# Sort stage of a graph kernel: each edge's destination term fetched by POOL from a node table in DRAM in place of its lookup on TensorE and VectorE

## The chip, the cores and the metric

The kernel runs on one core of a Trainium2 chip. The time is the device time of one execution in microseconds (us). The core has a matrix engine (TensorE; PE in the rows, with its weight loads as PEld), a vector engine (VectorE, DVE), a scalar engine (ScalarE, ACT), GpSimd (POOL) and SyncE (SP). They run side by side and wait for each other by semaphores. DMA transfers are issued by SP and ACT, and by POOL where the rows are chosen by an index (indirect transfers: gathers and scatters).

## The reference, cut to what matters

50,000 nodes with 256 features, 25,000 edges from a source to a destination node. Two layers; the stage that is changed serves the first.

```python
h = relu(layernorm(x))
feat_align = concatenate([h[src], h[dst]], axis=-1)      # 25000 x 512
s = feat_align @ W_align.T + b_align                     # one score an edge
s = leaky_relu(bn_eval(s), 0.01)
e = exp(s - segment_max(s, src)[src])
attn = e / (segment_sum(e, src)[src] + 1e-8)
context = elu(segment_sum(attn * bn_eval(h[dst] @ W_att.T + b_att), src))
x = x + gru(context, h)                                  # then the second layer
```

`W_align` has two halves of 256 numbers. So the score of an edge is a number of its source node plus a number of its destination node. The kernel calls these numbers terms.

## The kernel before, in words

The kernel is a chain of phases with a barrier between two of them. Four matter here.

- `edges_phase` loads the edges, 128 partitions x 196, and makes the parts of each key (`hi`, `lo`, `hi2`, `lo2`). `pay` holds what is later sorted.
- `norm_phase` normalises the rows in 98 groups of 512. At its end PE has the two terms of every node in `dots`. They are copied to `by_group` (L1254), turned, and copied to `terms`, 128 x 392 x 2 (L1259).
- `sort_phase` finds for each edge its place in two orders, by source (l = 0) and by destination (l = 1), and sends the edge's three numbers to its place by source.
- `sorted_phase` loads the sorted list.

`sort_phase` works through 49 groups of 4 steps. A step takes one column of 128 edges, with k = 0 to 3. For each list l in a step:

- PE adds the edges to a histogram in PSUM (L1041), ACT copies the histogram to `run` (L1084).
- PE looks up, by a one-hot matrix of the low part of the key (`ohlT`), the rows of the tables `run` and `coarse` (L1048). Each table has 2 x 392 columns: the first 196 of each half give the place, the other 196 hold the terms. That makes 4 matmuls of 392 columns for a list and step. Tables and weights are of type fp32r, written `ONE_PASS` in the code.
- DVE picks the edge's own column from each row with a one-hot of the high part: `before` (L952) for the place, `value` (L957) for the term. A third operation, `inside` (L945), counts equal keys in the same step; it reads `keyrow` in PSUM, which PE writes one step ahead (L1024). `keyrow` has one buffer: PE writes step k+1 only once DVE has finished `inside` of step k.
- DVE also builds the one-hots of the group two ahead (L930, L932): four operations after each of the steps 1 and 2, eight after step 3. PE turns them (L1013) after steps 1 and 2, and ACT copies them out (L1069).

At the end of a group DVE adds up places and terms (L979, L980, L983). POOL waits for that and issues 4 indirect scatters (L1094). Every 7 groups a span ends, and DVE and PE carry the histogram over to a new base (`end_span`, `begin_span`, `seed`).

The order on each engine is the order in which the code is written. There is no scheduler. The queue of POOL is strictly in order too.

## Time and profile before

| | us |
|---|---|
| median of 3 runs | 5610.51 |
| lowest, highest | 5608.29, 5615.41 |
| the profiled execution's own time | 5615.59 |
| its span | 5613.8 |
| PE busy over the span | 5085.9 (91%) |
| DVE busy | 4195.0 (75%) |
| ACT busy | 2852.0 (51%) |
| POOL busy | 2148.4 (38%) |

Busy time is the time in which an engine executes something. It is an average over phases with quite different limits. The sort stage lies between about 426 and 1045 us. A row of the timeline gives the start, the duration, the engine, the line of the kernel, what is written from what, and in brackets how long the engine was idle before it and what released it. Rows with xN are N instructions merged. Two successive starts tell more than a duration, since the engines overlap one instruction's end with the next one's start.

### The profile page before, as it was taken

The numbers are of one execution on the slowest core, as the hardware profiler recorded it, in microseconds if no ns is written. First come the engines' busy times: TensorE is split into PE (matmuls) and PEld (weight loads), VectorE is DVE, ScalarE is ACT, GpSimd is POOL, SyncE is SP. The second block draws the span as 40 slices with busy tenths as digits, with TensorE's granted clock in tenths as the row PEclk, the third lists the DMA queues.
The fourth block names the chain that finished last, engine by engine and source line by source line (L and its number), as shares of the span: only waits on it lengthen the run. The fifth ranks groups of instructions, "written<-read, shape, count | busy, mean of one in ns | idle before, by whom it ended". The sixth has DMA issues, their size and how long they took to land. (4 is left out here: it accounts for less than half of the span.)

```text
span 5613.8 us, 95309 instructions
## 1 busy us (share of the span) xinstructions
PE 5085.9 (91%) x25668; PEld 3924.1 (70%) x25668; DVE 4195.0 (75%) x11752; ACT 2852.0 (51%) x4672; POOL 2148.4 (38%) x2211
## 2 busy tenths in 40 slices
PE   6897888599799999999999988879979987999899
PEld 3456777488688888888888877734449976555677
DVE  7988989588677777777777774368879943666566
ACT  5773444244355555555555543435548743455343
POOL 2332333265244444444444436644420075544000
PEclk9998999799899999999999999989999999999999
DMA  7990000166444444444444428879979987998799
GB/s 300 398 400 3 2 3 2 51 212 214 161 139 139 141 139 140 140 139 141 138 142 138 143 98 267 290 272 341 329 257 343 315 296 261 310 306 293 316 419 389
DMA packets 446597, 1197.13 MB, mean 213 GB/s; under 512 B 75814, under 2 KB 131516, under 8 KB 446426
## 3 DMA queue, kind: packets, MB, share of 16 engines
q1 hardware_dynamic: 241984, 596.74, 31.6%
q10 hardware_dynamic: 112666, 410.19, 18.5%
q0 software_dynamic: 91776, 188.25, 10.9%
q8 instruction: 68, 1.11, 0.1%
q14 instruction: 103, 0.84, 0.0%
HBM read 674.21 MB, written 566.42 MB: 221 GB/s over the span
## 5 line engine op out<-in xcount | busy, mean ns | idle before, releaser
L1971 POOL DMA_INDIRECT gi_a<-raw,all_dst_last x392 | 411.2, 1049 | 449.7 <-DVE gi_sum L2082 380.6
L1563 POOL DMA_INDIRECT gru_c<-context,all_src_last x392 | 472.4, 1205 | 117.0 <-issue 105.8
L1691 ACT ACTIVATE gru_new<-gru_pre,gru_bias 128x512 f32<-128x512 f32 x196 | 142.0, 724 | 731.7 <-DVE gru_pre L1761 731.7
L1572 POOL TENSOR_TENSOR gru_rstd<-gru_rstd,all_minus_half 128x4 f32<-128x4 f32 x98 | 102.3, 1044 | 870.4 <-DVE gru_shift L1797 870.4
L2161 ACT ACTIVATE go_aT<-go_yt,all_coef 128x512 f32<-128x512 f32 x392 | 296.4, 803 | 269.4 <-DMA go_yt<-yT 236.2
L647 DVE TENSOR_SCALAR sg_same<-sg_keyrow,sg_ids 128x128 f32<-128x128 f32 x784 | 211.6, 343 | 276.2 <-PE sg_keyrow L600 276.2
L615 PE MATMUL sg_total<-sg_msg,sg_same 128*128 128x256 f32 x1568 | 370.2, 390 | 51.2 <-DMA sg_msg<-z,all_dst_otherT 21.1
L2197 PE MATMUL go_prod<-all_w2b,go_aT 128*128 128x256 f32 x1568 | 364.7, 387 | 32.7 <-ACT go_aT L2161 28.9
L664 ACT COPY sg_out<-sg_total 128x512 f32<-128x512 f32 x392 | 229.5, 585 | 306.9 <-PE sg_total L615 306.9
L615 PEld LDWEIGHTS sg_total<-sg_msg,sg_same 128*128 128x128 f32 x1568 | 294.8, 193 | 105.2 <-issue 52.1
L2197 PEld LDWEIGHTS go_prod<-all_w2b,go_aT 128*128 128x128 f32 x1568 | 292.4, 191 | 105.4 <-ACT go_aT L2161 56.8
L2225 DVE TENSOR_TENSOR go_lin<-go_prod,go_wide 128x512 f32<-128x512 f32 x392 | 261.1, 686 | 133.1 <-PE go_prod L2197 125.5
L1094 POOL DMA_INDIRECT src_sorted<-all_src_pay,srt_place x196 | 189.1, 965 | 433.7 <-DVE srt_place L983 388.6
L1986 PE MATMUL gi_prod<-gi_sumT,all_w2a 128*128 128x512 f32 x784 | 353.7, 594 | 0.0
L1986 PE MATMUL gi_prod<-gi_sumT,all_w1a 128*128 128x512 f32 x784 | 352.9, 593 | 0.0
L2064 DVE BATCH_NORM_STATS2 gi_stats_now<-gi_y 128x6 f32<-128x512 f32 x388 | 258.6, 687 | 103.7 <-ACT gi_y L2019 99.0
L575 POOL DMA_INDIRECT sg_msg<-z,all_dst_otherT x196 | 186.8, 953 | 386.2 <-POOLq L95 326.7
L2082 DVE SCALAR_TENSOR_TENSOR gi_sum<-gi_a,gi_has,gi_r 128x512 f32<-128x512 f32 x392 | 277.3, 749 | 64.5 <-issue 35.8
L1497 PEld LDWEIGHTS gi_turn<-all_ident,gi_sum 128*128 128x128 f32 x1568 | 178.6, 142 | 194.8 <-DVE gi_sum L2082 108.2
L1084 ACT CAST srt_run<-srt_hist 128x392 fp32r<-128x392 f32 x392 | 181.9, 492 | 210.3 <-PE srt_hist L1041 171.7
L57 DVE TENSOR_TENSOR gru_h_low<-gru_hT,gru_h_up 128x1024 fp32r<-128x1024 f32 x98 | 120.1, 1226 | 225.4 <-ACT gru_h_up L1664 223.1
L1497 PE MATMUL gi_turn<-all_ident,gi_sum 128*128 128x128 f32 x1568 | 211.0, 278 | 71.4 <-DVE gi_sum L2082 71.3
(393 smaller groups left out, 15166.6 us busy)
## 6 DMA issues: line engine op xcount, KB each, us to landing
raw<-sg_out SPq DMA_DIRECT2D x98, 1024.0 KB
yT<-gi_y ACTq DMA_DIRECT2D x196, 512.0 KB
go_yt<-yT SPq DMA_DIRECT2D x196, 512.0 KB
hT<-nrm_hT ACTq DMA_DIRECT2D x98, 512.0 KB
gru_hT<-hT SPq DMA_DIRECT2D x98, 512.0 KB
nrm_x<-in_x SPq DMA_DIRECT2D x97, 512.0 KB
h<-nrm_h ACTq DMA_DIRECT2D x97, 512.0 KB
gru_x<-in_x SPq DMA_DIRECT2D x97, 512.0 KB
```

The source lines that it names most:

```text
L615: ins = pe.matmul(total[k][:, j * D:(j + 1) * D], same[s][:, k, j, :], msg[s][:, k, :], start=True, stop=True)
L647: ins = dve.tensor_scalar(same[s][:, k, j, :], keyrow[at.slot(2)][:, k, :], ids[s][:, 2 * j, k:k + 1], None, ALU.is_equal)
L664: act.copy(out[s][:, k, :], total[k][:, :]).then_inc(s_out, 1)
L1497: ins = pe.transpose(bank[:, k * P:(k + 1) * P], src[:, k, c * P:(c + 1) * P], C.ident[:, :])
L1563: pool.indirect_dma_start(c4[g % 4][:, k, :], None, ctx_dram, bass.IndirectOffsetOnAxis(ap=edges.last[:, n:n + 1], axis=0)).then_inc(s_c[g ...
L1971: pool.indirect_dma_start(a4[at.slot(4)][:, 2 * j:2 * j + 2, :].rearrange("p k c -> p (k c)"), None, raw, bass.IndirectOffsetOnAxis(ap=edg ...
L1986: ins = pe.matmul(prod[s][o][:, :], w[:, k, o * P:(o + 1) * P], sumT[s][:, k, :], start=k == 0, stop=k == KC - 1)
L2064: dve.bn_stats(stats_now[at.slot(2)][:, o, :], y[s][:, o, :]).then_inc(s_mean, 1)
L2082: dve.scalar_tensor_tensor(out=sum4[s][:, 2 * j:2 * j + 2, :], in0=a4[s][:, 2 * j:2 * j + 2, :], scalar=has[:, bass.ds(2 * g + j, 1)], in1 ...
L2161: act.activation(aT[s][:, c, :], yt[at.slot(4)][:, c, :], ACT.Relu, bias=coef[:, 1, c:c + 1], scale=coef[:, 0, c:c + 1]).then_inc(s_aT, 1)
L2197: ins = pe.matmul(prod[s][j][:, k, :], aT[s][:, c, (2 * j + k) * P:(2 * j + k + 1) * P], w[:, c, :], start=c == 0, stop=c == KC - 1)
L2225: dve.tensor_tensor(lin[at.slot(2)][:, 2 * j:2 * j + 2, :], prod[at.slot(2)][j][:, :, :], wide[:, :, :], ALU.add).then_inc(s_lin, 1)
```

## The change

The term of an edge's destination no longer comes from the lookup.

- `norm_phase` writes the destination terms of all nodes to a table in DRAM, `dst_terms`, with two DMAs on SP. `terms` in SBUF keeps the source terms alone. SP waits until the DMAs have landed before the phase ends.
- `edges_phase` has one more DVE operation, which makes `term_row`, the row of each edge's destination in that table.
- In `sort_phase` the tables of list 1 lose their second half, so its lookups have 196 columns; those of list 0 keep 392. DVE has no `value` operation for list 1. The one for list 0 now stands behind both `before` operations.
- POOL issues 4 gathers a group into `dst_term`, two groups ahead: those of groups 0 and 1 at the start, and those of group g+2 behind the scatters of group g. DVE waits for them where it adds the two terms.

The core of the diff:

```diff
 def edges_phase
+                        link(dve.scalar_tensor_tensor(out=edges.term_row[:, :], in0=edges.hi[:, :], scalar=float(P), in1=edges.lo[:, :],
+                                                      op0=ALU.mult, op1=ALU.add))
 def norm_phase, SP
+                by_group_rows = dst_terms.rearrange("(g n) a -> g (n a)", n=ROWS)
+                for b in range(banks):
+                    n = min(HELD, NG - HELD * b)
+                    sync.wait_ge(s_held_out, b + 1)
+                    sync.dma_start(by_group_rows[HELD * b:HELD * b + n, :], by_group[b][1:2 * n:2, :]).then_inc(s_dst_terms, 16)
+                sync.wait_ge(s_dst_terms, 16 * banks)
 def norm_phase, DVE
-                        dve.tensor_copy(terms[:, :, :].rearrange("p (g k) j -> p g k j", k=T)[:, HELD * b:HELD * b + n, k, :],
-                                        turn[b][0][:, k * P:k * P + 2 * n].rearrange("p (g j) -> p g j", j=2)).then_inc(s_term, 1)
+                        dve.tensor_copy(terms[:, :].rearrange("p (g k) -> p g k", k=T)[:, HELD * b:HELD * b + n, k],
+                                        turn[b][0][:, k * P:k * P + 2 * n].rearrange("p (g j) -> p g j", j=2)[:, :, 0]).then_inc(s_term, 1)
 def sort_phase, tiles
-        run = [[sp.sb(f"run{l}{k}", [P, 2, 2 * HI], ONE_PASS) for k in range(2)] for l in range(2)]
-        coarse = [[sp.sb(f"coarse{l}{e}", [P, 2, 2 * HI], ONE_PASS) for e in range(2)] for l in range(2)]
+        LOOKED = (2 * HI, HI)
+        run, coarse = ([[sp.sb(f"{n}{l}{k}", [P, 2, LOOKED[l]], ONE_PASS) for k in range(2)] for l in range(2)]
+                       for n in ("run", "coarse"))
 def sort_phase, DVE at the start (was once for each list)
+                term = terms[:, :].rearrange("p (h c) -> p c h", c=2)
+                up, low = run[0][0][:, :, HI:], coarse[0][0][:, :, HI:]
+                link(dve.tensor_copy(up, term))
+                link(dve.tensor_tensor(low, term, up.bitcast(F32), ALU.subtract))
+                dve.tensor_copy(run[0][1][:, :, HI:], up.bitcast(F32)).then_inc(s_low, 1)
+                dve.tensor_copy(coarse[0][1][:, :, HI:], low.bitcast(F32)).then_inc(s_low, 1)
 def sort_phase, DVE in find
-                        if not first_group(n):
-                            dve.wait_ge(s_value[l], n)
-                        dve.scalar_tensor_tensor(out=waste[l][:, P + HI:], in0=look[l][k % 2][:, 1, :], scalar=1.0,
-                                                 in1=ohh[l][s][:, k, :], op0=ALU.mult, op1=ALU.mult,
-                                                 accum_out=value[l][:, k:k + 1]).then_inc(s_value[l], 1)
+                    if not first_group(n):
+                        dve.wait_ge(s_src_term, n)
+                    dve.scalar_tensor_tensor(out=waste[0][:, P + HI:], in0=look[0][k % 2][:, 1, :], scalar=1.0,
+                                             in1=ohh[0][s][:, k, :], op0=ALU.mult, op1=ALU.mult,
+                                             accum_out=src_term[:, k:k + 1]).then_inc(s_src_term, 1)
 def sort_phase, DVE at the end of a group
-                    dve.tensor_tensor(by_src.pay[:, bass.ds(T * g, T), 2], value[0][:, :], value[1][:, :], ALU.add).then_inc(s_place, 1)
+                    dve.wait_ge(s_dst_term[s], 16 * T * (u + 1))
+                    dve.tensor_tensor(by_src.pay[:, bass.ds(T * g, T), 2], src_term[:, :], dst_term[s][:, :], ALU.add).then_inc(s_place, 1)
 def sort_phase, PE in step
-                                pe.wait_ge(s_value[l], n - 1)
+                                pe.wait_ge(s_before[l], n - 1)
+                                if l == 0:
+                                    pe.wait_ge(s_src_term, n - 1)
 def sort_phase, POOL
+                def take_dst_terms(g):
+                    for k in range(T):
+                        n = T * g + k
+                        pool.indirect_dma_start(dst_term[g % 2][:, k:k + 1], None, dst_terms,
+                                                bass.IndirectOffsetOnAxis(ap=by_dst.term_row[:, n:n + 1], axis=0)
+                                                ).then_inc(s_dst_term[g % 2], 16)
+
+                for g in range(2):
+                    take_dst_terms(g)
                 for g in range(dm.EG):
                     pool.wait_ge(s_place, 3 * g + 3)
                     for k in range(T):
                         pool.indirect_dma_start(by_src.sorted, ...)
+                    if g + 2 < dm.EG:
+                        take_dst_terms(g + 2)
```

PE in step k = 1 of a group, before. The digits behind a name are the list and the buffer, so `look10` is list 1, `srt_turned` the turning of the next group's one-hots:

```order
L1041 MATMUL srt_hist0<-srt_ohh00,srt_ohl00 128x196 x2
L1048 MATMUL srt_look01<-srt_run01,srt_ohlT00 128x392 x2
L1048 MATMUL srt_look01<-srt_coarse00,srt_ohlT00 128x392 x2
L1041 MATMUL srt_hist1<-srt_ohh10,srt_ohl10 128x196 x2
L1048 MATMUL srt_look11<-srt_run11,srt_ohlT10 128x392 x2
L1048 MATMUL srt_look11<-srt_coarse10,srt_ohlT10 128x392 x2
L1024 MATMUL srt_keyrow<-all_ident,srt_keys00 128x128
L1024 MATMUL srt_keyrow<-all_ident,srt_keys10 128x128
L1013 MATMUL srt_turned<-all_ident_h,srt_ohl01 128x128 x8
```

And now:

```order
L1046 MATMUL srt_hist0<-srt_ohh00,srt_ohl00 128x196 x2
L1055 MATMUL srt_look01<-srt_run01,srt_ohlT00 128x392 x2
L1055 MATMUL srt_look01<-srt_coarse00,srt_ohlT00 128x392 x2
L1046 MATMUL srt_hist1<-srt_ohh10,srt_ohl10 128x196 x2
L1055 MATMUL srt_look11<-srt_run11,srt_ohlT10 128x196 x2
L1055 MATMUL srt_look11<-srt_coarse10,srt_ohlT10 128x196 x2
L1029 MATMUL srt_keyrow<-all_ident,srt_keys00 128x128
L1029 MATMUL srt_keyrow<-all_ident,srt_keys10 128x128
L1018 MATMUL srt_turned<-all_ident_h,srt_ohl01 128x128 x8
```

The number and order of the matmuls stay. The four lookups of list 1 shrink from 392 to 196 columns.

DVE in the same step, before; `lo2` and `hi2` are the parts of the keys from which the one-hots `ohl` and `ohh` are made:

```order
L945 SCALAR_TENSOR_TENSOR srt_waste0,srt_inside0<-srt_keyrow,srt_keys00,all_lower 128x128
L945 SCALAR_TENSOR_TENSOR srt_waste1,srt_inside1<-srt_keyrow,srt_keys10,all_lower 128x128
L952 SCALAR_TENSOR_TENSOR srt_waste0,srt_before0<-srt_look01,srt_ohh00 128x196
L957 SCALAR_TENSOR_TENSOR srt_waste0,srt_value0<-srt_look01,srt_ohh00 128x196
L952 SCALAR_TENSOR_TENSOR srt_waste1,srt_before1<-srt_look11,srt_ohh10 128x196
L957 SCALAR_TENSOR_TENSOR srt_waste1,srt_value1<-srt_look11,srt_ohh10 128x196
L930 TENSOR_SCALAR srt_ohl00<-all_iota,all_src_lo2 128x256
L932 TENSOR_SCALAR srt_ohh00<-all_iota,all_src_hi2 128x196
```

And now:

```order
L948 SCALAR_TENSOR_TENSOR srt_waste0,srt_inside0<-srt_keyrow,srt_keys00,all_lower 128x128
L948 SCALAR_TENSOR_TENSOR srt_waste1,srt_inside1<-srt_keyrow,srt_keys10,all_lower 128x128
L955 SCALAR_TENSOR_TENSOR srt_waste0,srt_before0<-srt_look01,srt_ohh00 128x196
L955 SCALAR_TENSOR_TENSOR srt_waste1,srt_before1<-srt_look11,srt_ohh10 128x196
L960 SCALAR_TENSOR_TENSOR srt_waste0,srt_src_term<-srt_look01,srt_ohh00 128x196
L933 TENSOR_SCALAR srt_ohl00<-all_iota,all_src_lo2 128x256
L935 TENSOR_SCALAR srt_ohh00<-all_iota,all_src_hi2 128x196
```

One operation is gone. The term of list 0, which stood ahead of the operation that waits for `look11`, now stands behind it. So two operations on PSUM follow that wait, as before.

POOL from the start of the sort stage, now (before, it has the rows of L1110, then L1094, alone):

```order
L1101 DMA srt_dst_term0<-dst_terms,all_dst_term_row 128x1 x4
L1101 DMA srt_dst_term1<-dst_terms,all_dst_term_row 128x1 x4
L1110 DMA src_sorted<-all_src_pay,srt_place0 25088x3 x4
L1101 DMA srt_dst_term0<-dst_terms,all_dst_term_row 128x1 x4
L1110 DMA src_sorted<-all_src_pay,srt_place1 25088x3 x4
L1101 DMA srt_dst_term1<-dst_terms,all_dst_term_row 128x1 x4
```

Four gathers stand behind the four scatters of each group, so POOL has 8 indirect transfers a group where it had 4.

## Rows read from the trace of the kernel before

**Rows 1.** Busy us of each engine in a stretch of the stage, clock, DMA
```profile
core 0: us, PE busy (x) PEld busy (x) DVE busy (x) ACT busy (x) POOL busy (x), PEclk, DMA share, GB/s
560.00:700.00 140.00, 123.68 (x949) 110.41 (x948) 128.58 (x820) 64.72 (x116) 45.31 (x47) 0.99 0.02 2
```

**Rows 2.** Waits, 440 to 1040 us: us in total, times, longest
```profile
PE srt_keyrow L1024 <- DVE srt_waste L945: 60.6, 47, 2.6
PEld srt_keyrow L1024 <- DVE srt_keys L937: 54.1, 39, 1.5
```

**Rows 3.** Timeline of one group: start, duration, engine, line, idle before
```profile
722.42 0.36 DVE L952 SCALAR_TENSOR_TENSOR srt_waste<-srt_look,srt_ohh 128x196 f32<-128x196 f32 x1 [0.22 <-PE srt_look L1048]
...
724.98 0.35 DVE L945 SCALAR_TENSOR_TENSOR srt_waste<-srt_keyrow,srt_keys,all_lower 128x128 f32<-128x128 f32 x1
...
725.73 0.52 PEld L1024 LDWEIGHTS srt_keyrow<-all_ident,srt_keys 128*128 128x128 f32 x4 [1.38 <-DVE srt_keys L937]
...
728.32 0.36 DVE L952 SCALAR_TENSOR_TENSOR srt_waste<-srt_look,srt_ohh 128x196 f32<-128x196 f32 x1 [0.28 <-PE srt_look L1048]
...
730.19 0.35 DVE L952 SCALAR_TENSOR_TENSOR srt_waste<-srt_look,srt_ohh 128x196 f32<-128x196 f32 x1
...
730.68 0.59 PEld L1024 LDWEIGHTS srt_keyrow<-all_ident,srt_keys 128*128 128x128 f32 x4
...
733.78 0.36 DVE L952 SCALAR_TENSOR_TENSOR srt_waste<-srt_look,srt_ohh 128x196 f32<-128x196 f32 x1 [0.22 <-PE srt_look L1048]
```

**Rows 4.** Timeline, PE from list 1 of step k = 1 on
```profile
727.20 0.34 PE L1041 MATMUL srt_hist<-srt_ohh,srt_ohl 128*128 128x196 bf16 x2
...
727.32 0.60 PE L1048 MATMUL srt_look<-srt_run,srt_ohlT 128*128 128x392 f32 x2
...
727.76 0.53 PE L1048 MATMUL srt_look<-srt_coarse,srt_ohlT 128*128 128x392 f32 x2
...
728.12 0.60 PE L1024 MATMUL srt_keyrow<-all_ident,srt_keys 128*128 128x128 f32 x4
...
728.56 0.61 PE L1013 MATMUL srt_turned<-all_ident_h,srt_ohl 128*128 128x128 bf16 x8
...
729.01 0.33 PE L1041 MATMUL srt_hist<-srt_ohh,srt_ohl 128*128 128x196 bf16 x2
```

**Rows 5.** Timeline elsewhere: fp32r matmuls of 256 columns, and float32 weight loads
```profile
4201.06 0.28 PE L64 MATMUL go_prod<-go_w_low,go_a_up 128*128 128x256 f32 x1
4201.18 0.28 PE L64 MATMUL go_prod<-go_w_up,go_a_up 128*128 128x256 f32 x1
...
404.49 0.86 PEld L1497 LDWEIGHTS nrm_turn<-all_ident,nrm_h 128*128 128x128 f32 x8 [0.85 <-ACT nrm_h L1341]
```

**Rows 6.** Timeline, POOL: a group's first scatter, with the second of one
```profile
520.28 0.96 POOL L1094 DMA_INDIRECT src_sorted<-all_src_pay,srt_place  x1 [6.56 <-DVE srt_place L983]
521.54 0.95 POOL L1094 DMA_INDIRECT src_sorted<-all_src_pay,srt_place  x1 [0.30 <-issue]
...
534.49 0.95 POOL L1094 DMA_INDIRECT src_sorted<-all_src_pay,srt_place  x1 [9.44 <-DVE srt_place L983]
...
547.40 0.96 POOL L1094 DMA_INDIRECT src_sorted<-all_src_pay,srt_place  x1 [8.16 <-DVE srt_place L983]
```

**Rows 7.** Scatters of the stage and gathers of the GRU phase: ns min/median/max
```profile
L1094 POOL DMA_INDIRECT src_sorted<-all_src_pay,srt_place x196: 952/958/1197, 463.7 to 1035.3; - x196
...
DMA to landing us min/median/max: 2.1/2.1/3.4
...
L1563 POOL DMA_INDIRECT gru_c<-context,all_src_last x392: 942/1155/1535, 1499.4 to 3293.4; - x196
```

**Rows 8.** Timeline, DVE: edges, end of the norm phase, start of the sort stage
```profile
24.30 0.36 DVE L792 SCALAR_TENSOR_TENSOR all_dst_lo<-all_dst_hi,all_dst_lo 128x196 f32<-128x196 f32 x1
...
422.39 1.43 DVE L1259 COPY all_terms<-nrm_turn 128x128 f32<-128x128 f32 x8 [0.22 <-PE nrm_turn L1315]
...
424.20 0.56 DVE L1263 COPY all_dst_count<-nrm_hist 128x392 f32<-128x392 f32 x1
...
431.10 0.50 DVE L879 CAST srt_run<-all_terms 128x392 fp32r<-128x392 f32 x1
...
433.07 0.15 DVE L885 COPY srt_base<-srt_look 128x1 f32<-128x1 f32 x1
```

More of the change, by code:

```diff
@@ L816, in _, with sort_phase @@
                 sync.wait_ge(s_load, 16 * (4 if rest else 2))
-def sort_phase(nc, dm, C, lists, terms):
+def sort_phase(nc, dm, C, lists, terms, dst_terms):
     HI = dm.AC // 2
@@ L837, in sort_phase @@
         base = [sp.sb(f"base{l}", [P, 1]) for l in range(2)]
-        run = [[sp.sb(f"run{l}{k}", [P, 2, 2 * HI], ONE_PASS) for k in range(2)] for l in range(2)]
-        coarse = [[sp.sb(f"coarse{l}{e}", [P, 2, 2 * HI], ONE_PASS) for e in range(2)] for l in range(2)]
-        waste = [sp.sb(f"waste{l}", [P, 2 * HI + P]) for l in range(2)]
-        before, inside, value = ([sp.sb(f"{n}{l}", [P, T]) for l in range(2)] for n in ("before", "inside", "value"))
+        LOOKED = (2 * HI, HI)
+        run, coarse = ([[sp.sb(f"{n}{l}{k}", [P, 2, LOOKED[l]], ONE_PASS) for k in range(2)] for l in range(2)]
+                       for n in ("run", "coarse"))
+        waste = [sp.sb(f"waste{l}", [P, LOOKED[l] + P]) for l in range(2)]
+        before, inside = ([sp.sb(f"{n}{l}", [P, T]) for l in range(2)] for n in ("before", "inside"))
+        src_term, dst_term = sp.sb("src_term", [P, T]), [sp.sb(f"dst_term{s}", [P, T]) for s in range(2)]
         place = [sp.sb(f"place{s}", [P, T], I32) for s in range(2)]
         H = [sp.ps(f"hist{l}", [P, 2, HI]) for l in range(2)]
-        look = [[sp.ps(f"look{l}{k}", [P, 2, HI]) for k in range(2)] for l in range(2)]
+        look = [[sp.ps(f"look{l}{k}", [P, 2 - l, HI]) for k in range(2)] for l in range(2)]
         keyrow = sp.ps("keyrow", [P, 2, P])
@@ L851, in sort_phase @@
         s_keyrow = sp.sem("keyrow")
-        s_look, s_hist, s_run, s_inside, s_before, s_value = (
-            sp.sems(n) for n in ("look", "hist", "run", "inside", "before", "value"))
-        s_scat = sp.sems("scat")
+        s_look, s_hist, s_run, s_inside, s_before = (sp.sems(n) for n in ("look", "hist", "run", "inside", "before"))
+        s_src_term = sp.sem("src_term")
+        s_scat, s_dst_term = sp.sems("scat"), sp.sems("dst_term")
         def span(at):
@@ L875, in _ @@
                     dve.tensor_copy(base[l][:, :], scanned[l][:, dm.AC - 1:dm.AC]).then_inc(s_rowsum, 1)
-                for l, edges in enumerate(lists):
-                    term = terms[:, :, l].rearrange("p (h c) -> p c h", c=2)
-                    up, low = run[l][0][:, :, HI:], coarse[l][0][:, :, HI:]
-                    link(dve.tensor_copy(up, term))
-                    link(dve.tensor_tensor(low, term, up.bitcast(F32), ALU.subtract))
-                    dve.tensor_copy(run[l][1][:, :, HI:], up.bitcast(F32)).then_inc(s_low, 1)
-                    dve.tensor_copy(coarse[l][1][:, :, HI:], low.bitcast(F32)).then_inc(s_low, 1)
+                term = terms[:, :].rearrange("p (h c) -> p c h", c=2)
[4 more added lines that the diff above has]
+                dve.tensor_copy(coarse[0][1][:, :, HI:], low.bitcast(F32)).then_inc(s_low, 1)
                 for l, edges in enumerate(lists):
@@ L1003, in _ @@
                 seed(0)
-                pe.wait_ge(s_low, 4)
+                pe.wait_ge(s_low, 2)
                 def turn(g, s, l):
@@ L1172, in _, with norm_phase @@
                 dve.wait_ge(s_copy, 5)
-def norm_phase(nc, dm, C, x, w_align, h_out, hT_out, terms, lists):
+def norm_phase(nc, dm, C, x, w_align, h_out, hT_out, terms, dst_terms, lists):
     NG = dm.NG
@@ L2301, in build @@
         by_src, by_dst = Edges(sp, nc, dm, "src", 3, False), Edges(sp, nc, dm, "dst", 3, True)
-        terms, ends = sp.sb("terms", [P, dm.AC, 2]), sp.sb("ends", [P, dm.ET, 3])
+        terms, ends = sp.sb("terms", [P, dm.AC]), sp.sb("ends", [P, dm.ET, 3])
         by_src.weightT, by_dst.place = sp.sb("weightT", [P, dm.ET]), sp.sb("dst_place", [P, dm.ET], I32)
+        by_dst.term_row = sp.sb("dst_term_row", [P, dm.ET], I32)
         w_att = sp.sb("w_att", [P, KC, D])
@@ L2313, in build @@
         edges_phase(nc, dm, C, a["src"], a["dst"], by_src, by_dst, ctx_dram[dm.EPAD:, :])
-        norm_phase(nc, dm, C, a["x"], l0["W_align"], h, hT, terms, (by_src, by_dst))
-        sort_phase(nc, dm, C, (by_src, by_dst), terms)
+        norm_phase(nc, dm, C, a["x"], l0["W_align"], h, hT, terms, dst_terms, (by_src, by_dst))
+        sort_phase(nc, dm, C, (by_src, by_dst), terms, dst_terms)
         sorted_phase(nc, dm, C, by_src, "srt0t", ends)
```

7 lines of the change are left out of this document (5 added, 2 removed).

## The prediction, made before the changed kernel ran

> **What bounds the kernel now.** The change touches the sort stage and the two phases ahead of it. The other phases keep their instructions, so the page's shares over the whole span say little. I first read the busy times in a stretch of the stage: of 140 us DVE is busy 128.58, PE 123.68, ACT 64.72 and POOL 45.31, with the granted clock at 0.99 [rows 1]. DVE and PE are both close to full, so a share does not tell which of them sets the pace. Next come the waits. PE and its weight loads wait 60.6 and 54.1 us for DVE, 47 and 39 times, which is once a group and at one line, `keyrow` [rows 2].
>
> The timeline of one group shows the reason [rows 3]. The cycle runs from one `before` operation of list 1, step 3, to the next: 722.42 to 733.78, or 11.36 us. It has two parts.
>
> - The DVE part. DVE starts `before` at 722.42, once PE has delivered the lookup. It goes on without a break through the second operation, eight one-hots, keys and sums, and starts `inside` of the new group's step 0 at 724.98. When both of these are done, PE loads `keyrow` of step 1 at 725.73, after 1.38 us of idle. Length: 3.31 us.
> - The PE part. From 725.73 PE works through steps 1, 2 and 3, and DVE waits for it: 0.28 us ahead of `before` at 728.32, 0.22 us at 733.78. Length: 8.05 us.
>
> So the pace is set by PE in steps 1 to 3 and by DVE from the last lookup of a group to `inside` of the next. Step 0 of PE lies beside the DVE part and costs nothing. Every seventh group a span ends: those two intervals are 14.21 and 12.91 us [rows 6], 4.4 more than two normal ones. From the first scatter of the stage (463.7) to the first of the last group there are 48 intervals. The last scatter stands at 1035.3 [rows 7], three issues of 1.26 earlier is 1031.5, and 567.8 us by 48 is 11.83 on average.
>
> **The change part by part.**
>
> *Narrow lookups of list 1, on the PE part.* In list 1 of step 1 the histogram starts at 727.20, `keyrow` at 728.12 [rows 4]. That is 0.92 us for two matmuls of 196 bf16 columns and four lookups. The two `coarse` lookups alone take 727.76 to 728.12, or 0.18 us each for 392 columns. No row shows an fp32r matmul of 196 columns. From above it is bounded by 0.18, if it gets no shorter. The nearest row has 256 columns, and there the starts are 0.12 us apart [rows 5]. From below: eight float32 weight loads take 0.86 us, or 0.107 each [rows 5], and each lookup needs one. I take 0.12, the row nearest in width and type, since the weight load seems to be the floor. Saved: 4 x (0.18 - 0.12) = 0.24 us a step, and 3 x 0.24 = 0.72 us a group, since the fourth step is hidden. Over 48 intervals that is 34.6 us. In the 6 intervals that end a span, step 3 waits for the new base and not for the lookup, so 6 x 0.24 = 1.4 goes off: **-33.1 us**. With 0.107 it would be 4 x 0.073 x 3 = 0.88 a group, -40.5 in all; with 0.18 nothing.
>
> The Trainium skill, TensorE: Matmul & The Clock Gate, section "LDWEIGHTS (loading the stationary operand)", gives a load as its columns over 1.2 GHz, so 107 ns for 128 columns whatever the type; by it the term would be the larger one, about -40. The eight loads above agree, the 0.12 at 256 columns is a little over.
>
> *What is late next on this path?* `keyrow` of step 3 is loaded at 730.68, while DVE has both `inside` of step 2 done by about 730.27 (the next operation starts at 730.19 and the accumulator read takes 0.08 of it) [rows 3]. From the `before` at 728.32 to that point DVE's work is the same after the change. So with PE 0.24 us earlier a slack of 0.41 shrinks to 0.17. It holds, and this loop would cap the gain of a step at about 0.4.
>
> *One DVE operation less a step: 0 us.* On the face of it this is the largest saving, 196 operations of about 0.28 us start to start, 55 us. But DVE waits for PE in steps 1 to 3. In the DVE part two PSUM operations follow the wait as before, since the term of list 0 has moved behind it. So the saved operation turns into a longer wait for `look`. The DVE part stays at 3.31. At step 0, DVE gets to `inside` of step 1 0.28 us sooner, for which PE does not wait.
>
> *The gathers, on POOL.* Eight indirect issues a group in place of four. A scatter costs 1.26 us start to start (0.96 and 0.30 of issue) [rows 6]. Eight are 10.1 us against a new normal interval of 11.36 - 0.72 = 10.64. They fit, with 0.5 us to spare. The new wait of DVE is for gathers two groups old. They are issued 5.0 to 10.1 us behind the sums of group g and land 2.1 to 3.4 us later, the landing time of the scatters [rows 7], so by 13.5 us; they are wanted after two intervals, 21.3 us. Behind this wait stand the place sums and POOL's scatters, with nothing lost: 0 us. The first eight gathers go out while DVE prepares the stage.
>
> *The start of the stage.* DVE makes the table halves of list 1 from 431.10 to 433.07, in a chain that ends in PE's first seed [rows 8]. They go: **-1.97 us**.
>
> *The end of the norm phase.* The eight copies to `terms` (1.43 us together) get shorter; by the 0.15 us of a 128x1 copy [rows 8] at most 0.2 is saved. The two new stores go out when `by_group` is copied, at about 422.2, beside the copies to `terms`. With 2.1 to 3.4 us to land they are done at 424.3 to 425.6; DVE ends at 424.20 + 0.56 = 424.76 [rows 8]. The cost is between 0 and 0.9; I take **+0.3**.
>
> *The edges phase.* One more operation of the kind that takes 0.36 us [rows 8], in a chain of linked ones: **+0.4**.
>
> **Sum.** -33.1 - 2.0 + 0.3 + 0.4 = -34.4 us. The profiled execution took 5615.59, which lies 5.1 above the median of the runs, 5610.51. So 5581.2 for it, and 5576 as a median.
>
> **The rivals.**
>
> *A: the narrow lookup costs more, not less.* The tables are fp32r and named one-pass, but all such matmuls in the trace have 256 columns or more. If below that width a matmul were run in four passes, 196 columns would take as long as 784 single ones. By 0.18 us for 392 columns that is 0.36 less the overhead, say 0.34. A step then costs 4 x 0.16 = 0.66 us more. Step 0 hides it in its 1.38 us of idle; the other three give 1.97 a group, 48 x 1.97 - 6 x 0.66 = +91 us, so 5700. It decides from 0.18 us a lookup on. For it: no row excludes it. Against it: 392 and 256 columns follow the width (0.18, 0.12).
>
> *B: POOL becomes the bound.* It needs 4 x 1.26 + 4 x G for a gather cadence G. That exceeds 10.64 from G = 1.40 on. The gathers of the GRU phase took 1155 ns in the median and 1535 at most [rows 7], so with the 0.30 of issue G = 1.46 or 1.84. With 1.46 an interval is 10.9; spans give some of it back, and the time is 5576 to 5588. With 1.84 it is 12.4 where the average was 11.83: +27 for the intervals, 5636. Before and after meet near G = 1.7. Against: the scatters beside just this DVE and PE work took 958 in the median.
>
> The Trainium skill, DMA: Bandwidth & Descriptors, section "SWDGE vs HWDGE vs iDMA", says that DVE locks GpSimd out of SBUF while it runs in a mode that uses both ports, and GpSimd writes its descriptors there; by that rule the added gathers would be slowed by the one-hots. The median of 958 in a stage where DVE is busy for 92% shows little of it.
>
> *C: the lookups do not get shorter.* If something else than columns spaces them, such as a fixed cost for the float32 weights that the 392 columns hide, only the start of the stage gains: -1.3, so 5609.
>
> **How the numbers follow.** Forecast 0.66 (5562 to 5590); B in its mild form 0.10 (5585 to 5605); C 0.07; A 0.14; B in its strong form 0.03. A measurement can tell about 0.2% from no change, that is 11 us, so faster is under 5599 and slower over 5622. Faster: 0.66 and most of mild B, 0.74. Same: C and the rest of B, 0.09. Slower: 0.17. The range reaches from the low bound of the lookups (-42, and a few us for the slack) at 5562 up to 5612, which takes in C; it holds 0.83, and leaves out A and strong B.
>
> **What the profile after would show.** Starts of the 196-column lookups 0.12 us apart (0.107 to 0.18 for my bounds, 0.34 for A). List 1 of step 1 takes 0.68 us in place of 0.92. The first scatters of two groups are 10.6 us apart; DVE's idle time ahead of `before` of list 1 grows from 0.2 to about 0.3 us more. POOL is busy for some 75 to 80% of the stage, and each of its scatters still waits for DVE's sums; if they follow the gathers without such a wait, B holds. DVE never waits for `dst_term`. What would prove me wrong: a stage that is shorter by 50 us or more, since then DVE's saved operations did count; or a `keyrow` load in steps 2 and 3 that waits for `inside`, since then the loop above caps the gain.

## The result, and the profile after

| | before | after |
|---|---|---|
| median (lowest to highest) of 5 runs, us | 5610.51 (5608.07 to 5615.62) | 5577.36 (5574.22 to 5591.66) |
| the profiled execution's own time | 5615.59 | 5576.5 |
| its span | 5613.8 | 5574.8 |

After to before the ratio is 0.994, 95% interval 0.993 to 0.9951. The change makes the kernel 33 us faster; 5576 was forecast, with 5562 to 5612 as the range.

The stage again, with the busy times in the same stretch of 140 us (it answers to [rows 1]). The columns are start and end, length, busy time and instructions of PE, PEld, DVE, ACT and POOL, granted clock, DMA share, GB/s.

```profile
560.00:700.00 140.00, 119.47 (x995) 106.05 (x993) 122.79 (x763) 68.28 (x123) 97.00 (x98) 0.96 0.03 2
```

POOL has more than doubled, from 45.31 to 97.00, or 69%. DVE lost only 5.8 us though it has one operation less in each step; more groups fit into the stretch than before. The two waits of [rows 2] are still there, at the same place in the group (440 to 1005 us; total, times, longest), and DVE's wait for the lookup stands beside them:

```profile
POOL src_sorted L1110 <- DVE srt_place L988: 82.4, 48, 22.4
PE srt_keyrow L1029 <- DVE srt_waste L948: 77.3, 47, 3.1
DVE srt_waste L955 <- PE srt_look L1055: 63.0, 207, 2.3
PEld srt_keyrow L1029 <- DVE srt_keys L940: 59.7, 38, 1.6
```

No wait for `dst_term` by DVE is in this list. One group in the timeline, against [rows 3]:

```profile
701.73 0.36 DVE L955 SCALAR_TENSOR_TENSOR srt_waste<-srt_look,srt_ohh 128x196 f32<-128x196 f32 x1 [0.24 <-PE srt_look L1055]
...
702.30 0.50 DVE L933 TENSOR_SCALAR srt_ohl<-all_iota,all_src_lo 128x256 bf16<-128x256 f16 x1
702.50 0.35 DVE L935 TENSOR_SCALAR srt_ohh<-all_iota,all_src_hi 128x196 bf16<-128x196 f16 x1
702.77 0.27 DVE L933 TENSOR_SCALAR srt_ohl<-all_iota,all_dst_lo 128x256 bf16<-128x256 f16 x1
702.96 0.26 DVE L935 TENSOR_SCALAR srt_ohh<-all_iota,all_dst_hi 128x196 bf16<-128x196 f16 x1
...
704.37 0.35 DVE L948 SCALAR_TENSOR_TENSOR srt_waste<-srt_keyrow,srt_keys,all_lower 128x128 f32<-128x128 f32 x1
...
705.11 0.52 PEld L1029 LDWEIGHTS srt_keyrow<-all_ident,srt_keys 128*128 128x128 f32 x4 [1.58 <-DVE srt_keys L940]
...
712.33 0.36 DVE L955 SCALAR_TENSOR_TENSOR srt_waste<-srt_look,srt_ohh 128x196 f32<-128x196 f32 x1 [0.24 <-PE srt_look L1055]
```

The cycle is 712.33 - 701.73 = 10.60 us, before 11.36. DVE's part is 705.11 - 701.73 = 3.38 us, before 3.31. PE's part is 7.22, before 8.05. So PE gave 0.83 and DVE took back 0.07. Where PE's part got shorter is seen from list 1 of step 1 on, against [rows 4]:

```profile
706.58 0.34 PE L1046 MATMUL srt_hist<-srt_ohh,srt_ohl 128*128 128x196 bf16 x2
...
706.70 0.45 PE L1055 MATMUL srt_look<-srt_run,srt_ohlT 128*128 128x196 f32 x2
...
706.98 0.39 PE L1055 MATMUL srt_look<-srt_coarse,srt_ohlT 128*128 128x196 f32 x2
...
707.21 0.63 PE L1029 MATMUL srt_keyrow<-all_ident,srt_keys 128*128 128x128 f32 x4
```

From the histogram to `keyrow` it takes 0.63 us in place of 0.92. The two narrow `coarse` lookups take 706.98 to 707.21, or 0.115 each, where the wide ones took 0.18. The two `run` lookups take 706.70 to 706.98, or 0.28 together, where [rows 4] have 0.44.

POOL's queue, one round of it (start and duration):

```profile
704.61 1.00 POOL L1110 DMA_INDIRECT src_sorted<-all_src_pay,srt_place  x1 [0.57 <-DVE srt_place L988]
705.91 0.98 POOL L1110 DMA_INDIRECT src_sorted<-all_src_pay,srt_place  x1 [0.30 <-issue]
...
709.78 0.99 POOL L1101 DMA_INDIRECT srt_dst_term<-dst_terms,all_dst_term_row  x1 [0.30 <-issue]
711.07 1.03 POOL L1101 DMA_INDIRECT srt_dst_term<-dst_terms,all_dst_term_row  x1 [0.30 <-issue]
...
715.22 0.99 POOL L1110 DMA_INDIRECT src_sorted<-all_src_pay,srt_place  x1 [0.58 <-DVE srt_place L988]
```

A round is 10.61 us. Between two issues POOL shows 0.30 us of idle time (0.31 now and then), so of the 0.57 ahead of a round's first scatter only 0.27 is real waiting. POOL is near its limit, but DVE still sets the time of its round.

**Where the 39 us between the two spans come from.** The first scatter of the stage to the first of the last group: 567.9 us before (463.7 to 1031.6), 537.9 after (457.8 to 995.7), so -30.0. From the start of the sort stage to its first scatter -3.2, at the end of the norm phase +0.8, behind the last group -0.3, and +0.4 in the edges phase (from its first DVE operation to the next phase's it took 12.16 us and takes 12.54). The other 6.7 lie in work that the change leaves as it is (3.8 ahead of the end of the norm phase, 2.9 behind the stage).

### The profile page after: what moved, and what is told of

Same layout as the page of the kernel before. It is cut to its first block and busy times, and to the rows that moved or that the text cites. A ratio compares the mean times of both kernels' runs of the same rounds, so it can differ in the third digit from the quotient of the medians.

```text
span 5574.8 us, 95401 instructions
## 1 busy us (share of the span) xinstructions
PE 5040.3 (90%) x25668; PEld 3881.6 (70%) x25668; DVE 4147.0 (74%) x11357; ACT 2855.0 (51%) x4672; POOL 2350.3 (42%) x2407
## 5 line engine op out<-in xcount | busy, mean ns | idle before, releaser
L64 PE MATMUL go_prod<-go_w_up,go_a_up 128*128 128x256 f32 x784 | 231.9, 296 | 29.1 <-DVE go_a_low L57 29.1
```

Of the source, the lines that this page charges most:

```text
L64: ins = pe.matmul(bank, w, m, start=first and n == 0, stop=last and n == 2)
```

## The experiments

"Interval" is the time between two groups' first scatters on POOL where no span ends; "stage" is from the first scatter to the first one of the last group, both in the profiled execution. The ratio is to the kernel before on the same chip.

| | interval | stage | median us | ratio (95%) |
|---|---|---|---|---|
| before | 11.34 | 567.9 | 5610.51 | |
| after | 10.61 | 537.9 | 5577.36 | 0.994 (0.993 to 0.9951) |
| e1_wide | 11.37 | 569.9 | 5615.75 | 1.0002 (0.9991 to 1.0013) |
| e2_narrow | 10.52 | 532.1 | 5578.9 | 0.9936 (0.992 to 0.9953) |
| e3_no_gather | 10.52 | 531.2 | 5574.61 | 0.9934 (0.9917 to 0.995) |
| e4_in_gap | 10.32 | 527.3 | 5569.38 | 0.9924 (0.9907 to 0.9941) |
| e5_in_gap_no_gather | 10.23 | 520.6 | 5560.27 | 0.9905 (0.9888 to 0.9921) |
| v2_before_late | 10.59 | 540.6 | 5585.41 | 0.9945 (0.9928 to 0.9961) |
| v1_gap_late | 10.21 | 497.5 | 5536.03 | 0.9864 (0.9844 to 0.9884) |
| v3_late_no_gather | 9.49 | 493.4 | 5535.7 | 0.9858 (0.9842 to 0.9874) |
| v4_filled | 10.61 | 529.6 | 5573.76 | 0.9917 (0.9894 to 0.994) |
| v5_late_filled | 10.21 | 492.1 | 5528.51 | 0.9863 (0.9794 to 0.9932) |
| v6_before_filled | 11.34 | 565.0 | 5610.16 | 0.9991 (0.9965 to 1.0018) |

The medians of the kernel before beside these runs were 5613.27 (e1 to e4), 5616.47 (e5, v1 to v3) and 5613.92 (v4 to v6). In v5_late_filled one of four executions took 5572.48, the others 5527.48 to 5529.47; hence its wide interval.

### Which part of the change gives the gain

**e1_wide**, the change with the wide lookups of list 1 put back (and, not shown here, the filling of their second halves at the start of the stage):

```diff
-        LOOKED = (2 * HI, HI)
+        LOOKED = (2 * HI, 2 * HI)
-        look = ... [P, 2 - l, HI] ...
+        look = ... [P, 2, HI] ...
```

> The changed kernel with list 1 looked up over 392 columns again (the second half of its tables is filled as before but read by nobody); the gathers on POOL and DVE's one operation less a step stay. Theory (the gain is the width of list 1's lookups, on PE in steps 1 to 3): the interval between two groups' first scatters goes back from 10.61 to 11.3 to 11.4 us, the start of the stage is 2.0 us later, total 5608 to 5613. Rival (the saved DVE operation is what gives the gain): the interval stays at 10.6 and the total at 5577 to 5580.

**e2_narrow**, the kernel before with the narrow lookups alone:

```diff
-        run = ... [P, 2, 2 * HI] ...      # and coarse
+        run = ... [P, 2, LOOKED[l]] ...   # LOOKED = (2 * HI, HI)
-   value of list l reads look[l][k % 2][:, 1, :]
+   value of list l reads look[l][k % 2][:, 1 - l, :]
```

> The kernel before with one part of the change alone: list 1's tables and lookups are 196 columns wide. No gathers; DVE keeps its two operations for each list, and that of list 1 reads the place half a second time, so the attention term of the destination is not computed. Theory: the interval falls from 11.36 to 10.55 to 10.65 us, the whole gain without POOL's gathers and with DVE's 196 operations still there; the total is 5572 to 5577 (no stores at the end of the norm phase). The operation of list 1 now stands in the DVE part, as that of list 0 did after the change. Rival (the saved DVE operation is needed for the gain): the interval stays over 11.1 and the total over 5597.

Both came out by the theory, with small misses: e1_wide's median of 5615.75 lies 2.8 above its range, e2_narrow's interval 0.03 below and its median 1.9 above. With wide lookups the interval is 11.37 and the kernel is as slow as before, though DVE has one operation less a step and POOL its gathers. With narrow lookups alone it is 10.52, and the ratio is that of the whole change. DVE's wait for the lookup shows where the saved operation went. The first row is of the kernel before, the second of e1_wide, both from 470 to 980 us:

```profile
DVE srt_waste L952 <- PE srt_look L1048: 33.3, 129, 1.7
DVE srt_waste L956 <- PE srt_look L1056: 80.8, 172, 2.4
```

DVE waits 47.5 us longer. It has some 175 operations less in this stretch, which at 0.28 us each are 49 us.

In e2_narrow, with both operations, it waits 7.3 us in the same stretch:

```profile
DVE srt_waste L953 <- PE srt_look L1049: 7.3, 10, 1.6
```

The saved operation thus bought idle time of DVE and nothing else. But its room was nearly used up. Where one DVE operation on PSUM starts 0.28 us behind the other when it waits for nothing, `before` of list 1 in step 3 of e2_narrow starts 0.32 behind the operation ahead of it:

```profile
725.17 0.36 DVE L958 SCALAR_TENSOR_TENSOR srt_waste<-srt_look,srt_ohh 128x196 f32<-128x196 f32 x1
...
725.49 0.36 DVE L953 SCALAR_TENSOR_TENSOR srt_waste<-srt_look,srt_ohh 128x196 f32<-128x196 f32 x1
```

By an estimate from these rows, if PE's steps had got shorter by 0.1 us more, the operation would have counted. (The stage of e2_narrow begins 16 us late in its profiled execution, because the norm phase ahead of it ran slower that time. The interval and the stage in the table don't hold that.)

### What the gathers cost

**e3_no_gather**, the change without the calls of `take_dst_terms` and the wait for them:

```diff
-                    take_dst_terms(g + 2)
-                    dve.wait_ge(s_dst_term[s], 16 * T * (u + 1))
```

> The changed kernel without its 196 gathers on POOL; the destination's term is left at zero, so that part of the attention is not computed. Theory (POOL's eight issues a group fit and cost DVE next to nothing): DVE's part of the cycle goes from 3.38 back to 3.31 us, the interval from 10.61 to 10.5 to 10.55, the total to 5571 to 5575. Rival (POOL, busy or issuing for about 10.3 of 10.6 us, already holds the cycle up, or its descriptor writing slows DVE on all its operations): the interval falls to 10.3 or less and the total to 5562 or less.

The theory held: the interval is 10.52, 0.09 less. It is DVE's part that changes, and the one-hots in it. In the kernel after, the second one-hot is behind the first by 0.20 us, but the third behind the second by 0.27, where 0.19 is usual; the first takes 0.50 us where 0.28 is usual. Rows of one group alone can mislead, so here is the mean of all one-hots on the source's low part, 440 to 960 us, in the kernel after (behind the first bar stand busy us and mean ns):

```profile
L933 DVE TENSOR_SCALAR srt_ohl<-all_iota,all_src_lo 128x256 bf16<-128x256 f16 x184 | 61.0, 332 | 0.0
```

The same group in e3_no_gather:

```profile
L935 DVE TENSOR_SCALAR srt_ohl<-all_iota,all_src_lo 128x256 bf16<-128x256 f16 x188 | 53.0, 282 | 0.0
```

Without the gathers DVE's part is 3.30 us. The Trainium skill, DMA: Bandwidth & Descriptors, section "SWDGE vs HWDGE vs iDMA", says that DVE locks GpSimd out of SBUF in a mode that uses both ports while GpSimd writes descriptors. This case shows little of that. The scatters' mean rose from 965 ns before to 986 ns after, but the one-hots are the same in both and only the gathers are new; the last four scatters of the stage, with no DVE work beside them, took 0.96 to 0.97 us. The effect that had a price ran from the gathers to DVE: 50 ns in the mean on the first one-hot of a step, and 0.08 us on DVE's part. Whether it comes from POOL's issuing or from the transfers themselves no run tells apart.

### The gap that was given away, and how near POOL is

**e4_in_gap** moves one DVE operation, the term of list 0, back ahead of the wait for list 1's lookup:

```diff
                     for l in range(2):
                         dve.wait_ge(s_look[l], n + 1)
                         ... before[l] ...
+                        if l == 0: ... src_term ...
-                    ... src_term ...
```

> The changed kernel with one thing moved: DVE takes the attention term of list 0 ahead of its wait for list 1's lookup, not behind. Theory (the change gave away the gap in which this operation was free): DVE's part falls from 3.38 by 0.24 to 0.28 us; PE alone would allow an interval of 10.35, and POOL's eight issues (8 x 1.29 = 10.3) come close to it, so the interval is 10.33 to 10.4 and the total 5563 to 5568. Rival (what sets the pace is PE alone, and DVE's order does not matter): interval 10.6, total 5576 to 5578. Second rival (POOL holds the cycle): POOL's scatters stop waiting for DVE's sums and the interval is over 10.45.

10.32: the first theory, though just outside its ranges (10.33 to 10.4, and 5569.38 against 5563 to 5568). DVE's part lost the 0.28 us of an operation, from 3.38 to 3.10. What cannot be read off is whether POOL had become the bound; its wait was down to 0.38 us, 0.08 above the 0.30 of an issue:

```profile
565.64 0.98 POOL L1102 DMA_INDIRECT srt_dst_term<-dst_terms,all_dst_term_row  x1 [0.30 <-issue]
567.00 0.99 POOL L1111 DMA_INDIRECT src_sorted<-all_src_pay,srt_place  x1 [0.38 <-DVE srt_place L989]
```

**e5_in_gap_no_gather** is e4_in_gap without the gathers.

> The kernel with the term operation moved into the gap (e4_in_gap, interval 10.32, 5569.4 us) without its gathers; the destination's term is left at zero. It asks whether POOL, whose eight issues at 1.29 us start to start make 10.3, holds e4 up. Theory A (POOL is the bound there): the interval falls to 10.2 to 10.27 us, by what the missing gathers give in DVE's part and a little more (10.52 without gathers against 10.61 with them for the changed kernel, less 0.28), total 5560 to 5566. Theory B (PE and DVE alone hold e4 at 10.32): interval 10.30 to 10.33, total 5567 to 5570.

The interval is 10.23, inside theory A's numbers, but the step from 10.32 is 0.09, the same as without the move (10.61 to 10.52). DVE's part gives nearly all of it: 3.10 with the gathers, 3.03 without. So in e4_in_gap the gathers cost what they cost DVE's one-hots, and POOL was not yet the bound. Theory A's reason fell although its number held.

### DVE's part, taken down further

**v2_before_late** leaves the kernel before as it is and moves the four one-hots of step 3 out of DVE's part:

```diff
     def find(g, s, k):       # k = 0, 1: list k's one-hots of the next group's step 3
                ... inside[0], inside[1] ...
+               if late: one_hots(g + 1, 1 - s, T - 1, k)
     def step(at):
-                        one_hots(g + 2, s, T - 1)
     PE, turn(g, s, l)
-                    pe.wait_ge(s_oh, 4 * T * (g + 1))
+                    pe.wait_ge(s_oh, 4 * T * (g + 1) - 2 * (1 - l))
```

> The kernel before (wide lookups, no gathers) with one thing moved: of the four one-hots of a group's step 3, the two of list 0 are made behind inside of the next group's step 0 and the two of list 1 behind inside of its step 1, in place of at the end of the group, in DVE's part of the cycle. Theory (DVE's part, from the last lookup to inside of step 0, is one of the two terms of the cycle, and steps 1 to 3 have some 0.3 us of slack each): DVE's part falls from 3.31 by 0.76 to 2.55; steps 1 and 2 give back up to 0.1 each; interval 10.6 to 10.8, total 5577 to 5587, about as much as the whole change gains. Rival (the slack of the steps is smaller, and the moved one-hots only stop PE at keyrow of steps 1 and 2): interval 11.2 to 11.4, total 5604 or more.

The interval is 10.59, and the ratio 0.9945 is as good as the change's. DVE's part fell from 3.31 to 2.55 and PE's stayed (8.04). The cycle really is the sum of two parts: 0.76 taken off DVE's part gives 0.75 an interval, as 0.83 off PE's gives 0.82 in e2_narrow. It needs no gathers and no table in DRAM.

**v1_gap_late** has the change, the move of e4_in_gap and the move of v2_before_late:

> The changed kernel with the term operation of list 0 in the gap (as e4_in_gap) and with the same move of the one-hots as in v2_before_late; POOL keeps its 196 gathers. Theory A (POOL is the bound): its eight issues keep the interval at 10.3 us as in e4, and the total at 5565 to 5570, though DVE's part is 0.7 us shorter. Theory B (POOL has room, since only part of an issue's 1.29 us is needed): the interval falls to 9.6 to 9.8 and the total to 5535 to 5550.

**v3_late_no_gather** is the same without the gathers:

> The same kernel as v1_gap_late without the gathers; the destination's term is left at zero. It gives the price of the gathers once DVE and PE are faster. Theory A: interval 9.6 to 9.8 us and total 5535 to 5550, against 10.3 and 5567 with them, so the gathers cost some 25 us there, while they cost about 4 in the changed kernel. Theory B (steps 1 to 3 have no slack for the moved one-hots with narrow lookups): interval 10.1 to 10.3, total 5558 to 5566, with keyrow waiting for inside in steps 2 and 3.

Without gathers the interval is 9.49, below what was expected: steps 1 to 3 have room for the moved one-hots. With them it is 10.21, and POOL issues without a pause. From 470 to 980 us of v1_gap_late it waits for DVE 5 times, where the kernel after waited 45 times:

```profile
POOL srt_dst_term L1105 <- issue: 56.7, 186, 0.3
POOL src_sorted L1114 <- issue: 56.7, 186, 0.3
POOL src_sorted L1114 <- DVE srt_place L992: 12.3, 5, 6.6
```

So the queue of POOL has come to its own pace, 8 x 1.276 us, as theory A had it. But theory A's total (5565 to 5570) was wrong by 30 us; it came out at 5536.03, in theory B's range and the same as without gathers. The reason is that the interval of the table is read on POOL, and POOL held nobody up. The last operation of a group on DVE, and the scatter that it releases:

```profile
616.44 0.15 DVE L992 TENSOR_TENSOR srt_place<-srt_before,srt_inside 128x4 int32<-128x4 f32 x1
...
617.43 1.00 POOL L1114 DMA_INDIRECT src_sorted<-all_src_pay,srt_place  x1 [0.30 <-issue]
...
625.98 0.15 DVE L992 TENSOR_TENSOR srt_place<-srt_before,srt_inside 128x4 int32<-128x4 f32 x1
...
627.63 1.00 POOL L1114 DMA_INDIRECT src_sorted<-all_src_pay,srt_place  x1 [0.30 <-issue]
...
635.53 0.15 DVE L992 TENSOR_TENSOR srt_place<-srt_before,srt_inside 128x4 int32<-128x4 f32 x1
```

DVE and PE finish a group every 9.54 us, nearly as in v3_late_no_gather (9.49), and no wait of DVE or PE for POOL's work is in the trace. POOL falls behind: its scatters start 0.99 us after the sums, then 1.65, and 4.7 at most. When a span ends, DVE and PE lose over 3 us there and most often 2 more behind it, while POOL works off its queue. Over the seven groups of a span DVE and PE need 71 to 74 us (78 in the fourth) and POOL 7 x 10.21 = 71.5, so the gathers still fit. On POOL 34 intervals of +0.72 would make 24.5; the stages differ by 497.5 - 493.4 = 4.1. POOL is close to being the bound of this kernel, and is not.

v1_gap_late is the best version with a tight interval that still computes everything: 0.9864 of the kernel before.

### What the ends of the spans lost

The forecast took six intervals that follow a span's end to gain as the others do. They did not: together 77.2 us before, 78.6 after. The stretches of two of them in the kernel after (PE, PEld, DVE, ACT, POOL, then the clock) differ by 2.7 us:

```profile
524.40:535.10 10.70, 9.85 (x88) 8.85 (x86) 9.51 (x62) 6.10 (x12) 7.82 (x8) 1.00 0.03 3
...
601.80:615.20 13.40, 12.61 (x94) 10.71 (x92) 9.57 (x62) 7.08 (x14) 7.76 (x8) 0.88 0.02 2
```

DVE's busy time is nearly the same, PE's is 2.8 us longer, at a clock of 0.88 in place of 1.00. Cut finer around that span's end:

```profile
593.00:597.00 4.00, 2.91 (x29) 2.57 (x27) 3.65 (x16) 1.75 (x3) 3.09 (x4) 1.00 0.03 3
597.00:599.00 2.00, 0.03 (x1) 0.06 (x1) 2.00 (x8) 0.00 (x0) 1.31 (x2) 0.82 0.01 0
599.00:605.00 6.00, 6.00 (x18) 4.16 (x19) 3.53 (x25) 1.51 (x4) 2.39 (x3) 0.50 0.02 1
605.00:609.00 4.00, 4.00 (x38) 3.78 (x36) 3.04 (x19) 1.87 (x4) 3.08 (x4) 0.99 0.02 1
```

```profile
598.97 1.20 PE L1029 MATMUL srt_keyrow<-all_ident,srt_keys 128*128 128x128 f32 x4 [3.06 <-DVE srt_waste L948]
```

The last row is of PE's timeline. PE idles for 3.06 us while DVE makes the new base, and then the granted clock is 0.50 (the level of 1.2 GHz) for the next 6 us, from 599 to 605.

One of the six places is a case of its own, the fourth. There PE stops a second time, for 3.08 us and with no wait that the profile shows:

```profile
761.52 2.98 PE L1005 MATMUL srt_hist<-srt_start_at,all_ident 128*128 128x392 f32 x4 [3.08 <-issue]
```

All thirteen kernels have this stop at the same instruction (2.5 to 3.5 us; the kernel before 2.95), the interval there is 15.3 to 17.8 us on POOL, and its cause is open. At the other five places the 10 us from just ahead of `keyrow` on either have a clock of 1.00 or a mean of 0.83 or 0.66 to 0.68, which is 3 to 7 us at 0.50. The clock fell in this many cases: 2 of 5 in the kernel before and in e1_wide (intervals of 11.34 and 11.37 us); 4 in the kernel after, e2_narrow, e3_no_gather, v2_before_late and v1_gap_late; 3 in e4_in_gap and e5_in_gap_no_gather; 5 in v3_late_no_gather. So it came more often in every quicker kernel (those with filled stretches aside), but not in step with the speed. Nor does the length of PE's idle stretch decide it: 2.60 us in the kernel before and in v2_before_late alike, 3.06 in the kernel after. Each count is from one execution, and why the clock fell at one place and not at the next stays open.

**v4_filled, v5_late_filled, v6_before_filled** put work without use into that idle stretch, in the kernel after, in v1_gap_late and in the kernel before (there with `s_value`):

```diff
                         elif not at.last(dm.EG):
+                            if last_of_span(at):
+                                pe.wait_ge(s_before[1], n)
+                                for _ in range(11):
+                                    pe.matmul(look[1][0][:, 0, 0:P], C.ident[:, :], C.ident[:, :], start=True, stop=True)
                             key_rows(g + 1, 1 - s, 0)
```

> The changed kernel with 11 float32 matmuls of 128 columns, whose results nobody reads, put on PE in its idle stretch at the end of each of the six spans (in the changed kernel PE idles for about 3 us there, ahead of keyrow, and the granted clock stands at 0.50 to 0.72 for some 8 us behind it in most spans; two matmuls of keyrow take 0.46 us, so 11 take some 2.5). Theory (in five of six spans the group behind a span's end is longer because the clock fell to the lower level behind PE's idle stretch: 12.1 and 13.4 us against 10.7 where it stood at 1.00): with the stretch filled these intervals go to 10.7 us and the total falls by 6 to 12, to 5565 to 5571. Rival (the clock falls anyway, or the interval's length is DVE's work for the new base): the intervals stay at 12 to 13.4, total 5575 to 5580.

> The same 11 matmuls in v1_gap_late (5536.0 us), where POOL issues without a pause and holds the groups at 10.2 us. Theory: what PE wins at the ends of the spans is hidden behind POOL's queue in most spans, so the total falls by 0 to 4, to 5532 to 5537, though the clock behind a span's end stays higher. Rival: POOL's queue runs empty at the ends of the spans, and the gain is as in v4_filled, 6 to 12 us, total 5524 to 5530.

> The same 11 matmuls in the kernel before (wide lookups, no gathers). There three of the six intervals behind a span's end took 11.4 to 11.6 us at a clock of 1.00, two 12.9 and one 17.0. Theory: two or three of them come down to 11.4, the total falls by 2 to 7, to about 5605 to 5609, less than in the changed kernel, since the change left PE idle for longer shares of the time and its clock fell more often. Rival: no change, 5610 to 5613.

In v4_filled the clock behind the same span's end stays at 1.00 and the interval is short:

```profile
589.50:603.10 13.60, 12.48 (x100) 10.82 (x100) 12.39 (x69) 5.08 (x9) 8.27 (x9) 1.00 0.02 1
603.10:613.90 10.80, 9.97 (x88) 8.94 (x86) 9.55 (x62) 6.07 (x12) 7.77 (x8) 1.00 0.03 3
```

Together the six take 70.2 us (10.7 or 10.8 each, but for the fourth at 16.5, where PE still stops for 3.08 us with nothing to fill it and the clock falls to 0.50 behind that), 8.5 less than after; the stage is 8.3 shorter. In v6_before_filled they fall from 77.2 to 74.3 and the stage by 2.9. So the cause of the longer intervals is shown. In the totals it is less sure: v4_filled's ratio 0.9917 (0.9894 to 0.994) and the change's 0.994 (0.993 to 0.9951) overlap, v4_filled's median of 5573.76 is above the 5565 to 5571 that was expected, and v6_before_filled can't be told from no change.

v5_late_filled missed its theory and came out by its rival: the total is 5528.51 (5524 to 5530 was said), 7.5 less, and the stage is 5.4 shorter. The rival's reason holds too. In v1_gap_late POOL's queue ran empty behind most spans' ends (its scatters start 0.43 to 0.45 us after the sums again), so it could not hide what PE lost: intervals of 10.9 to 12.2 us behind four of the spans' ends went to 10.2 to 10.3. Three of its four executions lie below all of v1_gap_late's (5529.99 to 5551.70), but those ran on another chip, and the wide interval of the ratio leaves its lead unsettled.

## Why the prediction was right, step by step

- **What bounds the kernel.** Two parts, DVE's and PE's, were said to add up. e1_wide, e2_narrow and v2_before_late show it from both sides: 0.83 off PE's part gives 0.82 an interval and 0.76 off DVE's gives 0.75, and an operation of DVE in steps 1 to 3 is worth nothing.
- **Narrow lookups, -33.1.** The size of the term was a little low. 0.12 us a lookup was taken and 0.115 came for `coarse`, but the `run` pair fell by 0.16, so a step got 0.29 us shorter where 0.24 was said; that is what the lower bound of 0.107 gives. PE's part fell by 0.83 where 0.72 was said. The prediction calls a weight load 107 ns "whatever the type". The float32 loads fit; the bf16 loads of `turned` do not, at 0.069 each:

```profile
707.56 0.55 PEld L1018 LDWEIGHTS srt_turned<-all_ident_h,srt_ohl 128*128 128x128 bf16 x8
```

- **The loop over `keyrow`.** A slack of 0.17 us was said, and 0.22 is there (`inside` done at 709.35, the load at 709.57).
- **DVE's removed operation, 0 us.** Right: e2_narrow with it gains as much. One sign of it was misjudged. DVE's idle time ahead of `before` of list 1 was to grow by 0.3 us; it is 0.24 at 712.33 where it was 0.22. The lookup comes 0.24 sooner, and that uses up the operation saved. With PE's steps as they were (e1_wide) the wait does grow.
- **The gathers, 0 us.** Nearly: 0.09 an interval, some 3 to 4 us. They reach DVE through its one-hots (3.31 to 3.38 us), a path that the prediction did not name. That DVE never waits for `dst_term` was right, and so was that the scatters wait for DVE's sums. The cadence of 1.26 was 1.28 to 1.30. POOL was busy for 69% where 75 to 80% was said; twice the 45.31 of [rows 1] in the shorter intervals would have given 68%.
- **The ends of the spans.** This is the step that was wrong in kind. The prediction took one pair, 14.21 and 12.91 us, for every seventh group, though three of the six second intervals were 11.4 to 11.6, and it let all six get shorter by 0.72, 4.3 in all. They got 1.4 longer, because the clock fell at four of the five ordinary places and not at two. With PE kept busy (v4_filled against v6_before_filled) they are 74.3 - 70.2 = 4.1 apart, as forecast.
- **Start of the stage, -1.97.** The time from the stage's start to its first scatter fell by 3.2. At the first copy to `srt_base` behind the tables 2.4 of it are there, since list 0's copies got shorter too. The rest lies behind it, up to the first group's end, whose lookups are narrower.
- **End of the norm phase, +0.3.** +0.83, near the bound of 0.9: by_group's copy to the stage's start took 5.14 us and takes 5.97.
- **Edges phase, +0.4.** +0.38.
- **The sum, and where luck helped.** -34.4 was said; -30.0 - 3.2 + 0.8 + 0.4 - 0.3 = -32.3 is found in the traces, and the medians differ by 33.2. It is that close in part because misses cancel. Of the -30.0, the 34 plain intervals gave -25.3 (-24.5 said), the six that end a span -3.9 (-2.9), the six behind them +1.4 (-4.3), and the last two, in which DVE has no next one-hots to make, -2.2 (-1.4). The 5.7 us lost behind the spans' ends were made good by half by the larger saving on PE's part and the last two intervals, and 1.2 more came at the start of the stage.
- **Rivals.** A (a narrow fp32r matmul costs four passes) is excluded by 0.115 us. C (no gain from fewer columns) too. B did not come: POOL's own pace, 10.21 us in v1_gap_late, lies 0.4 below the new interval, and even there no engine waited for it. The gathers had a cadence of 1.29 and not the 1.46 that B took from the GRU phase. (Mild B was worked out as 5576 to 5588 and then given its chance for 5585 to 5605; the two do not agree.)

## What to carry to other kernels

Where two engines hand a cycle to and fro, time only what lies on the path in each engine's part. An operation taken away where its engine waits anyway is free time that nobody uses (as long as the wait lasts: in e2_narrow little of it was left), and moving four small operations out of the other engine's part (v2_before_late) was worth as much here as a new table, 196 gathers and narrower matmuls. After a change, look for the gap that an operation used to fill (e4_in_gap) and for who comes next: POOL, at 8 issues of 1.28 us. And read an interval on the engines that wait for each other, not on the queue behind them.

## What the runs showed of the hardware that was not expected

- A queue without a pause need not be the bound. In v1_gap_late POOL issued every 1.276 us and its groups were 10.21 us apart, while DVE and PE finished theirs every 9.54; POOL fell up to 4.7 us behind and made it up at the spans' ends. The total was that of the kernel without gathers (5536.03 and 5535.7).
- POOL's gathers slow one-hots of DVE that run beside them: 282 to 332 ns in the mean for the first of a step, and up to 500. DVE's part got 0.08 us longer.
- An idle stretch of PE of 2.6 to 3.1 us was followed by a granted clock of 0.50 for 3 to 7 us in many places, not in all: 2 of 5 in the kernel before, 4 of 5 after. 11 matmuls without use in the stretch (2.5 us of work) kept the clock at 1.00 behind all five, in both kernels.
- At one place of the stage PE stops for 2.5 to 3.5 us in every kernel with no wait in the profile. Its cause is open.
